# A routed mixture layer run in slots of the attention beside it

**Profiler page.** One profiled execution on the slowest core, in us unless ns is written; L12 is line 12 of the kernel. 1 busy time (PEld: TensorE's weight loads), 2 busy tenths in 40 slices (PEclk: granted clock), 3 DMA queues, 4 the chain that ended last, 5 costly groups with the idle time before them and its releaser, 6 DMA issues. The chain is left out here.

```text
span 1143.4 us, 24474 instructions
## 1 busy us (share of the span) xinstructions
PE 1022.9 (89%) x7466; PEld 535.6 (47%) x7466; DVE 876.9 (77%) x2807; ACT 649.0 (57%) x1189; POOL 440.0 (38%) x522
## 2 busy tenths in 40 slices
PE   4686999987999999969997999999899999999996
PEld 2353434336986333446662222222698887222221
DVE  6698899983556999863358999999554455999994
ACT  1241477761225778736641688888322224888886
POOL 5773266550002776441133143342000001777960
PEclk9897999998999999989997799999999999999999
DMA  9466022227884322423362022122688886333102
GB/s 296 141 240 226 20 77 70 65 62 187 212 219 109 84 70 72 125 87 131 129 206 94 25 68 66 55 71 61 161 222 212 213 217 160 85 92 83 40 19 75
DMA packets 132964, 138.60 MB, mean 121 GB/s; under 512 B 17664, under 2 KB 98048, under 8 KB 132864
## 3 DMA queue, kind: packets, MB, share of 16 engines
q1 hardware_dynamic: 126720, 124.78, 38.0%
q0 software_dynamic: 6144, 12.60, 3.7%
HBM read 80.69 MB, written 49.81 MB: 114 GB/s over the span
## 5 line engine op out<-in xcount | busy, mean ns | idle before, releaser
L697 ACT ACTIVATE PT<-ps 128x512 f32<-128x512 f32 x832 | 445.6, 599 | 106.6 <-PE ps L920 99.7
L1210 DVE CUSTOM_DVE_ANT_0 dump<-ps,zero 128x512 bf16<-128x512 f32 x512 | 321.7, 682 | 3.8 <-PE ps L847 3.8
L847 PE MATMUL ps<-Ks,Qs 48*128 48x512 bf16 (+3 forms) x1024 | 305.2, 353 | 13.4 <-DVE xn_sb L1101 5.3
L920 PE MATMUL ps<-Qs,Ks 50*128 50x512 bf16 (+3 forms) x1024 | 267.4, 344 | 20.0 <-ACT PT L697 14.6
L880 PE MATMUL ps<-PT,Vs 128*32 128x512 f32 (+2 forms) x2560 | 239.0, 455 | 4.1 <-ACT PT L697 1.4
L1210 DVE CUSTOM_DVE_ANT_0 dump<-ps,cst 128x512 bf16<-128x512 f32 (+3 forms) x512 | 223.9, 483 | 16.7 <-PE ps L847 12.4
L920 PEld LDWEIGHTS ps<-Qs,Ks 50*128 50x128 bf16 x1024 | 65.7, 94 | 228.7 <-ACT PT L697 177.2
L537 POOL COPY Vs<-v_sb 128x128 f32<-128x128 f32 x64 | 18.7, 296 | 397.9 <-DMA ys_d<-ye 282.3
L723 ACT ACTIVATE PT<-PT 128x1024 f32<-128x1024 f32 x62 | 65.6, 1058 | 185.5 <-DVE PT L1302 185.5
L1302 DVE TENSOR_TENSOR PT<-ps,we 128x1024 f32<-128x1024 f32 x62 | 75.9, 1225 | 96.7 <-PE ps L984 96.7
L847 PEld LDWEIGHTS ps<-Ks,Qs 48*128 48x128 bf16 x1024 | 83.7, 93 | 91.3 <-DVE mx L1210 61.6
(11 more groups left out here) (156 smaller groups left out, 1035.4 us busy)
## 6 DMA issues: line engine op xcount, KB each, us to landing
we<-in_e_dram SPq DMA_DIRECT2D x62, 320.0 KB, 3.6
Qs<-qk_d SPq DMA_DIRECT2D x128, 96.0 KB
Ks<-qk_d SPq DMA_DIRECT2D x128, 96.0 KB
we<-in_e_dram SPq DMA_DIRECT2D x39, 258.0 KB, 2.8
xe<-xs_d SPq DMA_DIRECT2D x62, 128.0 KB, 3.2
ys_d<-ye SPq DMA_DIRECT2D x62, 128.0 KB, 3.5
xs_d<-zero SPq DMA_DIRECT2D x14, 512.0 KB, 6.3
qk_d<-part SPq DMA_DIRECT2D x16, 384.0 KB, 2.8
```

The lines of the kernel that those rows point to most:

```text
L697: act.activation(dst, src, ACT.Exp, scale=SCALE[L]).then_inc(s["exp_done"], 1)
L847: mm = pe.matmul(ps[:, bank, 0:keys], Qs[r, g, h % 2, qt * P:(qt + 1) * P], Ks[r, g, h % 2, 0:keys], start=True, stop=True)
L920: mm = pe.matmul(ps[:, bank, c0:c0 + 512 - q0], Ks[r, g, h % 2, kt * P:(kt + 1) * P], Qs[r, g, h % 2, q0:], start=True, stop=True, skip_gr ...
L1210: dve.tensor_tensor_reduce(dump[:, n % 4, 0:N], ps[:, 3 + (at - 1) % 3, 0:N], extra, 1.0, -3.0e38, ALU.add, ALU.max, mx[:, g, h, qt:qt + 1 ...
```

**Timings so far.**

| | us |
|---|---|
| measured, median of 3 runs (lowest to highest) | 1150.62 (1145.72 to 1161.41) |
| the profiled execution, its own time | 1145.1 |
| its span in the profile | 1143.4 |
| TensorE busy (PE) | 1022.9 (89%) |
| VectorE busy (DVE) | 876.9 (77%) |
| ScalarE busy (ACT) | 649.0 (57%) |
| GpSimd busy (POOL) | 440.0 (38%) |

**Computes.**

```python
x = L0_attn_x
xn = _layernorm(x)
s = _L0_attn_ref(xn, ...)          # 16 heads of width 8, rotary, causal, softmax, output projection
g = _silu(_L0_ffn_ref(xn, ...))    # 8 experts, top 1
x = x + s * g
xn = _layernorm(x)
s = _L1_attn_ref(xn, ...)          # 16 heads of width 8, no mask
g = _silu(_L1_ffn_ref(xn, ...))    # 8 experts, top 2, and a shared one
x = x + s * g

def _moe_forward(...):             # inside _L0_ffn_ref
    assign = jnp.argmax(logits, axis=-1)
    ...
    xn = (disp - mu) * jax.lax.rsqrt(var + LN_EPS)
    xn = xn * ln_g[:, None, :] + ln_b[:, None, :]
    h = jax.nn.relu(jnp.einsum('etd,edf->etf', xn, W1) + b1[:, None, :])   # F = 512
    y = jnp.einsum('etf,efd->etd', h, W2) + b2[:, None, :]
```

**Patch.** Layer 0 alone changes. Its 32 groups run without a stop. From group 10 on, every second step (a slot) carries half of a unit, now of 128 rows, 39 units and 80 slots in all. The transpose of the next unit and the second product of the last one go to the free quarter of the PSUM bank of a row-maximum tile, which is signalled once both are written (the order of those tiles is changed so that the bank has that quarter free). The first product goes, in two halves, to bank 2, so that the scores for the exponentials have two banks instead of three; the two ReLUs of a half run on ScalarE after an exponential. The scatter is finished earlier: 5 tiles before the first group, 27 in the first five groups. Each scattered row carries the number of its token, and GpSimd writes the 128 results of a unit straight to their tokens' rows by an indirect write, which leaves out rows that hold no token. At the end of group 26 four plain transfers bring all results back; GpSimd waits for them in group 27. Cut to its core:

```diff
-U = 256
-UT = U // P
-UNITS = tuple(k * NB * TB * P // U + E - 1 for k in CHOICES)
+U = (128, 256)
+UT = (U[0] // P, U[1] // P)
+UNITS = tuple(k * NB * TB * P // u + E - 1 for k, u in zip(CHOICES, U))
...
-FIRST = (((3, 2), (2, 0), (0, 2), (3, 3), (2, 1), (0, 3), (1, 2), (1, 0),
-          (3, 0), (2, 2), (0, 0), (3, 1), (2, 3), (0, 1), (1, 1), (1, 3)),
+FIRST = (((2, 2), (2, 0), (0, 2), (2, 3), (2, 1), (0, 3), (1, 2), (1, 0),
+          (3, 0), (3, 2), (0, 0), (3, 1), (3, 3), (0, 1), (1, 1), (1, 3)),
...
+NST = (2, 3)
+
+EARLY, SCATTER_IN = 5, 9
+MIX_FROM = 10
+COLLECT, COMBINE0, TANH0 = 26, 27, 28
+
+
+def slot(t, i):
+
+    return (t - MIX_FROM) * 5 + i // 2 - 1
+
+
+def unit_half(t, i):
+
+    j, part = divmod(slot(t, i), 2)
+    return (j, part) if t >= MIX_FROM and j <= UNITS[0] else (None, None)
...
+                def feed_rows0(j):
+                    if j < UNITS[0]:
+                        wait(sp, s[f"yo{j % 2}"], 16 * ((j - 2) // 2))
+                        sp.dma_start(xe0[:, j % 4, :], xs_d[0][j * P:(j + 1) * P, :]).then_inc(s[f"xe{j % 2}"], 16)
+
+                def weights0(j, lo, hi):
+                    e = sp.value_load(tex[0:1, j:j + 1], min_val=0, max_val=E - 1)
+                    return epack[0][bass.ds(e, 1), :, lo:hi].rearrange("o p n -> (o p) n")
+
+                def feed_up0(j):
+                    if j < UNITS[0]:
+                        src = weights0(j, W_1, NW[0])
+                        wait(sp, s["h_ready"], 2 * j - 2)
+                        sp.dma_start(we[:, j % 2, W_1:NW[0]], src).then_inc(s[f"wu{j % 2}"], 16)
+
+                def feed_down0(j):
+                    if j < UNITS[0]:
+                        src = weights0(j, 0, W_1)
+                        wait(sp, s["ye_ready"], j - 1)
+                        sp.dma_start(we[:, j % 2, 0:W_1], src).then_inc(s[f"wd{j % 2}"], 16)
+
+                def mixture0(t, i):
+                    if t == MIX_FROM - 2 and i == 7:
+                        sp.wait_ge(s["routed"], 2)
+                        for j in (0, 1):
+                            feed_up0(j)
+                            feed_down0(j)
+                    if t == MIX_FROM - 1 and i == 5:
+                        sp.wait_ge(s["scattered"], 16 * NT)
+                        feed_rows0(0)
+                        feed_rows0(1)
+                    j, part = unit_half(t, i - 1)
+                    if part == 1 and j >= 0:
+                        feed_rows0(j + 2)
+                        feed_up0(j + 2)
+                    elif part == 0 and j >= 1:
+                        feed_down0(j + 1)
+                    if t == COLLECT and i == 7:
+                        for par in (0, 1):
+                            sp.wait_ge(s[f"yo{par}"], 16 * ((UNITS[0] + 1 - par) // 2))
+                        for n in range(0, NT, 8):
+                            sp.dma_start(yg_sb[:, n:n + 8, :], rows(ys_d[0])[:, n:n + 8, :]).then_inc(s["gathered"], 16)
+
+                def mixed_attention():
+                    for t in range(NB * NG):
+                        b, g = t // NG, t % NG
+                        if NG <= t + NG - 1 < NB * NG:
+                            load((t - 1) // NG + 1, (t - 1) % NG)
+                        for i in range(1, len(STEPS[0]), 2):
+                            if i == 3 and t + 1 < NB * NG:
+                                maxima((t + 1) // NG, (t + 1) % NG)
+                            mixture0(t, i)
...
-                        beside(t, k, NG)
-
-                def beside(t, k, slots):
-
-                    rows_, u = CHOICES[L] * NT, t - NG * HALF
+                        if t < SCATTER_IN:
+                            at, rows_, n = t * NG + k, NT - EARLY, SCATTER_IN * NG
+                            for i in range(at * rows_ // n, (at + 1) * rows_ // n):
+                                scatter(EARLY + i)
+                        for i in ((0, 2), (4,), (6,), (8,))[k]:
+                            j, part = unit_half(t, i)
+                            if part == 0 and j >= 1:
+                                send_home(j - 1)
+                        if t == COMBINE0 and k == 0:
+                            pool.wait_ge(s["gathered"], 16 * NT // 8)
+                        if COMBINE0 <= t < COMBINE0 + 2:
+                            add_shared((t - COMBINE0) * NG + k)
+
+                def send_home(j):
+                    pool.wait_ge(s["ye_ready"], j + 1)
+                    pool.indirect_dma_start(ys_d[0], bass.IndirectOffsetOnAxis(ap=xe0[:, j % 4, P:P + 1].bitcast(U32), axis=0),
+                                            ye[:, j % 2, 0, :], None, bounds_check=NT * P - 1, oob_is_err=False
+                                            ).then_inc(s[f"yo{j % 2}"], 16)
...
+                if L == 0:
+                    for n in range(EARLY):
+                        scatter(n)
...
+                def hidden0(j, part):
+                    if 0 <= j < UNITS[0]:
+                        act.wait_ge(s["h_psum"], 2 * j + part + 1)
+                        wait(act, s["ye_ready"], j - 1)
+                        for k in (0, 1):
+                            c = 2 * part + k
+                            ins = act.activation(h0[:, j % 2, c, :], ps[:, 2, k * P:(k + 1) * P], ACT.Relu,
+                                                 bias=we[:, j % 2, W_B1 + c:W_B1 + c + 1])
+                        ins.then_inc(s["h_ready"], 1)
...
-                                src = ps[:, (n_steps * t + i) % 3, :]
+                                src = ps[:, (n_steps * t + i) % NST[L], :]
...
+                                if L == 0 and i % 2 and t >= MIX_FROM:
+                                    j, part = unit_half(t, i - 1)
+                                    if part is not None:
+                                        hidden0(j, part)
...
+                def mixture_out(bank, j, part):
+
+                    if part == 0 and j >= 1:
+                        k = j - 1
+                        pe.wait_ge(s["h_ready"], 2 * k + 2)
+                        pe.wait_ge(s[f"wd{k % 2}"], 16 * (k // 2 + 1))
+                        for c in range(FC):
+                            mm = pe.matmul(ps[:, bank, 3 * P:4 * P], h0[:, k % 2, c, :],
+                                           we[:, k % 2, W_2 + c * P:W_2 + (c + 1) * P], start=(c == 0), stop=(c == FC - 1))
+                        return mm
+                    if part == 1 and j + 1 < UNITS[0]:
+                        pe.wait_ge(s[f"xe{(j + 1) % 2}"], 16 * ((j + 1) // 2 + 1))
+                        return pe.transpose(ps[:, bank, 3 * P:4 * P], xe0[:, (j + 1) % 4, 0:P], idb)
+
+                def first_pass(b, g, n, carried=None):
...
+                    if carried:
+                        mm = mixture_out(bank, *carried) or mm
                     mm.then_inc(s["s_ready"], 1)
...
+                def mixture_up(j, part):
+                    if 0 <= j < UNITS[0]:
+                        pe.wait_ge(s["xeT_ready"], j + 1)
+                        pe.wait_ge(s[f"wu{j % 2}"], 16 * (j // 2 + 1))
+                        wait(pe, s["h_ready"], 2 * j + part)
+                        for k in (0, 1):
+                            c = 2 * part + k
+                            mm = pe.matmul(ps[:, 2, k * P:(k + 1) * P], we[:, j % 2, W_1 + c * P:W_1 + (c + 1) * P],
+                                           xeT[:, j % 2, 0:P], start=True, stop=True)
+                        mm.then_inc(s["h_psum"], 1)
...
-                                wait(pe, s["exp_done"], n_steps * t + i - 2)
-                                bank, c0 = (n_steps * t + i) % 3, 0
+                                wait(pe, s["exp_done"], n_steps * t + i + 1 - NST[L])
+                                bank, c0 = (n_steps * t + i) % NST[L], 0
...
+                                carried = unit_half(t, i) if L == 0 and i % 2 == 0 and unit_half(t, i)[1] is not None else None
                                 if not (final and g >= 2):
-                                    for n in range(i * 16 // n_steps, (i + 1) * 16 // n_steps):
-                                        first_pass(b + (g + 2) // NG, (g + 2) % NG, n)
+                                    end = (i + 1) * 16 // n_steps
+                                    for n in range(i * 16 // n_steps, end):
+                                        first_pass(b + (g + 2) // NG, (g + 2) % NG, n, carried if n == end - 1 else None)
...
+                                if carried:
+                                    mixture_up(*carried)
...
+                def mixture_in(bank, j, part):
+                    if part == 0 and j >= 1:
+                        k = j - 1
+                        wait(dve, s[f"yo{k % 2}"], 16 * (k // 2))
+                        dve.tensor_tensor(ye[:, k % 2, 0, :], ps[:, bank, 3 * P:4 * P], we[:, k % 2, W_B2:W_B2 + P],
+                                          ALU.add).then_inc(s["ye_ready"], 1)
+                    if part == 1 and j + 1 < UNITS[0]:
```

(61 more changed lines are left out.)

112 lines of the change are left out of this document (66 added, 46 removed).

**Predicted.** TensorE and VectorE were taken as full in layer 0's attention. Gain 106 - 84 + 16 = 38 us, new waits 29 us: 1150.6 - 38 + 29 = 1142, said as 1140 us, 8 times in 10 between 1112 and 1168.

**Effect.** The kernel now needs 5.2% more time.

The changed kernel takes 1206.19 us (1200.99 to 1209.76), the kernel before 1155.92 us, with one more run than in the table ahead (1145.72 to 1161.41). The ratio is 1.0525, with a 95% interval of 1.0491 to 1.0559: slower by 5.3%. The span of the profiled execution is 1205.4 us where it was 1143.4.

A forecast was written before the change was run, and what follows sets the result against it.

The forecast's parts named there:

- What leaves: Between the two halves of layer 0's attention: all 106 us of the mixture standing there go.
- What TensorE gets in their place: Inside layer 0's attention: 39 units of 128 rows at 2.15 us add 84 us, with 16 us back.
- The 16 us: In 16 groups of layer 0: TensorE fills the 1.0 us per group lost waiting for VectorE, 16 us back.
- The waits in the slots: In layer 0's attention: two score banks and four small ReLUs a unit cost 0.2 us on each of 78 slots, 16 us.
- strongest way to the other side: Slots: chain of TensorE, ScalarE, VectorE and weight transfer costs 0.6 us a slot, adding 31 us, 1171 us; no own chance.
- The second bank: Layer 0's second score pass, two banks instead of three: 0.3 us on each of 16 groups without units, 5 us.
- Scatter and collection: GpSimd in layer 0: 27 scatter tiles within five groups, ahead of causal masks, 5 us; results collected in one piece, 3 us.

**Why the prediction was wrong.**

The forecast was 1140 us, a gain of 10; measured were 1206.19 against 1155.92, a loss of 50. Point by point:

- **What leaves.** It said that the 106 us of the mixture by itself go. They did: 105 us between the two halves of the attention are gone. This step was right.
- **What TensorE gets in their place.** It said 84 us for 39 units at 2.15 us, less 16 us that TensorE had lost in waiting for VectorE, 68 us net. With only TensorE's part of the units in the slots, on constants and with no hand-over, the 16 groups took 203.5 us where they took 125.4 without units: 78 us. The step was right in kind and 10 us too low. The 16 us were its weak part: they were read from waits of TensorE's weight loads, 7.8 us in 60, while its matmuls, which the loads overlap, were busy for 87.45 of 90 us in that stage. Against the 84 us of work only 6 came back. It means that nearly all of the moved work is paid again, since TensorE was full before: this kernel, which leaves out all but TensorE's part, took 1142 us beside 1146 for the kernel before.
- **The waits in the slots.** This is the step that failed, and the main cause. The forecast put 0.2 us on each of 78 slots, 16 us. With everything in place the same 16 groups took 257.8 us: 54 us beyond TensorE's own part, 0.7 us a slot. TensorE was idle for 36.8 us there, against 1.0 us with its part alone, and 34.8 us of that are waits which the profile names: 16.0 ahead of the second product and 7.2 ahead of the first, both for ScalarE's ReLU, 10.7 for the unit's rows, 0.9 for row maxima. The other 18.5 us are not waits: the same 2027 matmuls are busy for so much longer. 5.5 of them lie in the first of these groups, where the clock was 0.50 for 13.7 of its 19.1 us; the last 13 us, in the other fifteen, have no cause shown. The prediction had named such a chain as its strongest way to the other side, at 0.6 us a slot and 1171 us; of its links the weight transfer shows no wait, and the rows, which it didn't name, do.
- **Why these waits weren't hidden.** The program puts the steps of a unit between those of attention on each engine, and they hand it on within a slot or two: first product on TensorE, ReLU on ScalarE, second product on TensorE, bias on VectorE. ScalarE does its ReLU behind an exponential, which itself needs a score tile from TensorE; at 305 us the ReLU stood behind a copy and an exponential, and TensorE was idle for 1.34 us until it was done. Taking one wait away moved part of it: with the second product a unit later its 16.0 us went and 7.4 came back at other waits, and the groups won 9.7 us; with the rows asked for earlier 10.4 us went and 3.6 were won; with both, and filler at the start, the groups were 4.7 us shorter than with filler alone.
- **The clock at the start.** Nothing in the forecast answered to it. The granted clock was 0.50 from 110 to 160 us, and the first three groups took 44.3 us instead of 27.2. With three more filler products ahead of the attention they took 27.8 us and the kernel 1184.63 us, 21.6 us less, or 16.5 us less when each is set against the kernel before beside it. It is the second cause. The fall stood behind a single idle time of TensorE, 1.27 us at 105 us, while it waited for the first row maximum; the later one, at the first group with units, stood behind one of 1.40 us for a transfer of the attention's own data. The Trainium skill ("TensorE: Matmul & The Clock Gate", "HAM oscillation — how this bites in real kernels") describes falls of the clock after TensorE has waited. The two falls of this trace agree, but the kernel before with two banks waited 0.7 us at this place and kept its clock, and the kernel with nine fillers and most of the units' products left out fell at 119.7 us with no wait listed, so what decides it stays open.
- **The second bank.** It said 5 us, 0.3 us in each group without units. In the kernel before with this edit alone a group took 8.60 us instead of 7.86 and the kernel 22 us longer. In the changed kernel the plain groups took 8.33 us, 0.47 more than before. With TensorE's part of the units alone they took 8.33 with two banks and 7.69 with three: at 0.64 us in 16 such groups that is 10 us, twice the forecast, of which the new order of the row-maximum tiles may give some back. In the groups with units the third bank brought nothing, 203.5 us with two and 207.1 with three, though there the first product stood at another place too.
- **Scatter and collection.** 5 us were put on a scatter of 27 tiles within five groups. The kernel spreads them over nine, three a group, and it cost nothing that shows, since with three banks these groups took 7.6 to 7.8 us. 3 us were put on the collection; GpSimd waited 4.0 us for it, and the last four groups took 7.6 us longer in all, with the clock at 0.61 and 0.50 in 520 to 540 us.

Of the loss in the profile, 62 us of span, the groups with units and the mixture that they replace make 27 us: 78 of work and 54 of hand-overs and what came with them against 105 saved. The slow clock at the start makes 17. Of the other 18 us the missing bank makes some 6, an estimate from 0.47 us in each of 12 groups; the wait for Qs ahead of the units and the low clock at the end of layer 0 stand beside it, and their shares weren't measured apart. With TensorE's work alone the units would have been worth 105 - 78 = 27 us; the kernel with that part alone, which still has two banks and the collection, took 1142 us beside 1146, so that little would have been left even then.

**What to carry to other kernels.**

Work moved into slots beside a stage whose engine is already full isn't hidden; it is paid again, and the gain is only what the old place lost in ramps and waits (here 105 - 78 = 27 us). That gain has to be set against each hand-over in a slot: all that came with TensorE's own work here cost 0.7 us a slot, and to loosen one link moved 7.4 of 16.0 us of waiting to others, and 5.4 of 10.4. Waits of weight loads beside busy matmuls (here 7.8 us in 60, with TensorE busy for 97%) weren't room for 16 us of work. Before such a change, draw the full loop of one unit with the order of work on each engine, and count the PSUM bank and the first idle time at each change of stage as costs of their own.

**What the runs showed of the hardware that was not expected.**

- A busy TensorE can stay at the lower clock. In the changed kernel it was at 0.50 from 110 to 160 us with 49.04 of 50 us busy; with most of the units' products left out it was at 0.50 from 260 to 500 us with 225.75 of 240 us busy. Those groups took 17.7 us where they took 15.9 with all products and nearly the full clock: less work on TensorE went with a slower kernel. What holds the clock there isn't shown.
- The same kernel doesn't always meet the same clock. The kernel before ran from 1143.1 to 1172.6 us in the runs of this study and the kernel with nine fillers from 1175.2 to 1199.7 us; the low clock at the start costs 16.5 us in the profiles, which is of the size of that spread. The longer runs have the lower mean clock (the kernel before 0.966 at 1143.1 us, 0.946 at 1162.7 and 0.936 at 1172.6; with nine fillers 0.969 at 1175.2 and 0.939 at 1199.7), but no profile of them shows where it fell.
- A row of matmuls is longer than what it costs: the second product's eight instructions show 1.16 us and the next row starts after 1.00 us. The Trainium skill says why ("Perfetto Trace Analysis", "Tensor Engine Instruction (MATMUL, LD_WEIGHTS)"): the end of a TensorE instruction is estimated, not observed. The trace agrees, by this 0.16 us.
